# Weight sums one place later, down weights in twelve pieces behind the transposed tiles

**Profile.** The page is one execution under the profiler, slowest core; times in us unless marked ns, Lnnn a source line. Parts: engine busy times, 40 slices in busy tenths (PEclk is TensorE's granted clock), DMA queues, the critical chain, the costliest instruction groups (busy, mean ns, idle before and its releaser), DMA issues.

```text
span 1045.7 us, 17157 instructions; the slowest of 8 cores (1037.7 to 1045.7 us)
## 1 busy us (share of the span) xinstructions
PE 975.6 (93%) x5167; PEld 467.5 (45%) x5167; DVE 563.7 (54%) x991; ACT 470.8 (45%) x787; POOL 233.8 (22%) x238
## 2 busy tenths in 40 slices
PE   8999999999999999979876888999999999999997
PEld 4655444454545454434332333444444444444443
DVE  3243847656566565634845455554586555553333
ACT  3577555656455555423523344443324544443211
POOL 3124502233023330010112233333000333322000
PEclk9999999999999999989997999999999999999999
DMA  9999766444534447466793666645663544420121
GB/s 171 156 127 204 132 126 134 125 103 120 94 105 104 109 100 167 112 120 132 162 192 88 113 121 121 121 81 101 176 197 101 111 81 81 79 44 1 68 84 71
DMA packets 124695, 121.20 MB, mean 116 GB/s; under 512 B 83904, under 2 KB 100416, under 8 KB 121536
## 3 DMA queue, kind: packets, MB, share of 16 engines
q0 software_dynamic: 21648, 50.88, 29.2%
q1 hardware_dynamic: 102816, 69.04, 26.6%
q10 hardware_dynamic: 144, 0.20, 0.1%
HBM read 120.63 MB, written 25.17 MB: 139 GB/s over the span
## 4 chain that ended last, share of the span: by engine, by line
PE 62%; DMA 20%; DVE 6%; issue 4%; SPq 3%; POOL 2%; ACT 2%; DVEq 0%; ACTq 0%; POOLq 0%
PE pb L865 16%; DMA arena<-wgu 15%; PE pb L727 8%; PE pb L794 7%; PE pb L734 4%; PE pb L760 4%; PE pb L674 3%; PE pb L569 3%; PE pb L584 3%; SPq L1682 2%; PE pb L741 2%; PE pb L717 2%; PE pb L499 2%; POOL arena L1648 2%; DMA arena<-xT 2%
## 5 line engine op out<-in xcount | busy, mean ns | idle before, releaser
L794 PE MATMUL pb<-arena 128*128 128x512 f16 x1344 | 296.4, 381 | 37.9 <-DVE arena L1353 23.3
L794 PEld LDWEIGHTS pb<-arena 128*128 128x128 f16 x1344 | 130.6, 98 | 202.4 <-issue 50.1
L865 PE MATMUL pb<-arena 128*128 128x512 f16 (+2 forms) x792 | 166.8, 373 | 0.0
L1648 POOL TENSOR_TENSOR arena<-arena 128x512 f16<-128x512 f16 x72 | 86.2, 1199 | 274.1 <-ACT arena L1085 255.6
L727 PE MATMUL pb<-arena 128*128 128x512 bf16 x512 | 120.8, 379 | 2.4 <-ACT arena L931 2.4
L1624 POOL TENSOR_TENSOR arena<-arena 128x512 f32<-128x512 f32 (+3 forms) x81 | 89.2, 1101 | 150.7 <-ACT arena L996 147.7
L865 PEld LDWEIGHTS pb<-arena 128*128 128x128 f16 x792 | 76.6, 98 | 89.6
L1147 DVE BATCH_NORM_STATS2 st<-arena 128x6 f32<-128x512 f32 x160 | 102.9, 685 | 10.3 <-DVE arena L1268 2.9
L1085 ACT ACTIVATE arena<-arena 128x512 f16<-128x512 f32 x72 | 45.4, 630 | 120.5 <-DVE arena L1353 120.5
L996 ACT ACTIVATE arena<-pb 128x512 bf16<-128x512 f32 (+2 forms) x144 | 78.4, 558 | 30.0 <-PE pb L569 18.2
L914 ACT ACTIVATE rs<-mv,epsc 128x2 f32<-128x2 f32 (+3 forms) x49 | 14.4, 294 | 144.4 <-DVE mv L1379 67.9
(11 more groups left out here) (168 smaller groups left out, 1179.5 us busy)
## 6 DMA issues: line engine op xcount, KB each, us to landing
arena<-wgu POOLq DMA_DIRECT2D x24, 1024.0 KB, 8.5
arena<-x SPq DMA_DIRECT2D x7, 2048.0 KB, 10.7
x2d<-arena SPq DMA_DIRECT2D x32, 256.0 KB, 2.6
y<-arena SPq DMA_DIRECT2D x15, 512.0 KB, 3.0
arena<-xT POOLq DMA_DIRECT2D x6, 1024.0 KB, 25.9
arena<-wdT POOLq DMA_DIRECT2D x12, 512.0 KB, 11.1
od<-arena SPq DMA_DIRECT2D x32, 128.0 KB, 1.8
arena<-od SPq DMA_DIRECT2D x16, 256.0 KB, 5.4
```

Source lines behind the costliest of these rows:

```text
L794: mm = t.matmul(pb[bank][:], w[:, m, ch, :], x[:, ch, :], start=(first and ch == 0), stop=(ch == 3), skip_group_check=not first)
L865: mm = t.matmul(pb[bank][:, 0:hi - lo], hs[h][:, 128 * j:128 * (j + 1)], wd_blk[h // 8][:, h % 8, lo:hi], start=(h == 0), stop=(h == NH - 1))
L1648: g.tensor_tensor(hv, hv, u, OP.mult).then_inc(done, 1)
```

**Timings so far.**

- time, median of 3 runs: 1046.72 us (1045.64 to 1047.81)
- the profiled execution's own time: 1047.05 us
- span of its slowest core (core 5): 1045.7 us
- spans of the eight cores: 1037.7 to 1045.7 us
- busy share PE / DVE / ACT / POOL: 93% / 54% / 45% / 22%
- L794 (`product`, the seven block products): x1344, 296.4 us busy, idle before it 37.9 us
- chain of work that ended last: PE 62%, DMA 20%, of which the gate and up weights (`arena<-wgu`) 15%
- granted clock of TensorE, core 5: 0.62 in 546 to 558 us, 0.83 in 558 to 571 us, 1.00 in the stretches behind them up to 932 us
- first pass of products / second pass (core 5): about 558 to 715 us / about 801 to 955 us

**Reference program.**

```python
# layer 0: causal attention (d_k 128), then a gated low-rank expert block, each + residual and layernorm
x = _layernorm(x + _L0_attn_ref(x, Wq, Wk, Wv, Wo))
x = _layernorm(x + _L0_ffn_ref(x, Wr, A, Bw))
# layer 1: decayed linear attention, then the gated block
x = _layernorm(x + _L1_attn_ref(x, ...))          # x3 in the kernel
def _L1_ffn_ref(x, w_gate, w_up, w_down):         # int32 weights, scale 1/127
    gate = jnp.einsum('bsd,hd->bsh', x, wg)       # hidden 3072
    up = jnp.einsum('bsd,hd->bsh', x, wu)
    h = jax.nn.silu(gate) * up
    return jnp.einsum('bsh,dh->bsd', h, wd)
x = _layernorm(x + _L1_ffn_ref(x, ...))
```

**Patch.** Three things. In a pass, `weight_sums` parts 0 and 1 of pair N + 2 (before: N + 3) stand at the end of pair N, and parts 2 and 3 of pair N + 1 (before: N + 2) stand in the middle of pair N. Ahead of the first pass GpSimd waits until all eight transposed tiles of x3 have landed, and only then requests the third weight slot (`load_raw(2)`, before behind `y3_sb` 8), the first two pieces of the down weights (before four, in front of that slot) and two gathers. The other ten pieces of the down weights follow one in each of the first ten pairs (before: eight pieces in the first eight pairs).

```diff
@@ dve_prog
-                weight_sums(N0 + 2, (0, 1))
                 for N in range(N0, N0 + NPR):
                     n = N - N0
                     last = n == NPR - 1
                     corner(N, Z, snap_w, p_mm[6], sw_sb, c22_sb)
-                    if n + 2 < NPR:
-                        weight_sums(N + 2, (2, 3))
+                    if 0 < n < NPR - 1:
+                        weight_sums(N + 1, (2, 3))
                     v.wait_ge(p_mm[2], 2 * N + 2)
...
                     corner(N, Z, snap_u[N % 2], p_mm[3], su_sb, c21_sb)
                     if not last:
                         corner_11(N + 1)
-                    if n + 3 < NPR:
-                        weight_sums(N + 3, (0, 1))
+                    if n + 2 < NPR:
+                        weight_sums(N + 2, (0, 1))
@@ pool_prog
             gather(3)
             gather(7)
-            r_ring.wait_filled(g, ("Q", 7, 7))
             for i in range(4):
-                load_wd(0, i)
-            g.wait_ge(y3_sb, 8)
+                g.wait_ge(x3T_ld[i], 32)
             load_raw(2)
+            load_wd(0, 0)
+            load_wd(0, 1)
             gather(8)
             gather(9)
...
                         load_raw(N + 3)
-                    if N < 8:
-                        if N == 0:
-                            g.wait_ge(sp_sb, 56)
-                        load_wd(1 + N // 4, N % 4)
+                    if N < 10:
+                        load_wd((N + 2) // 4, (N + 2) % 4)
```

**Effect.** Change in run time: -3.8%.

| | before | after |
|---|---|---|
| time, median | 1046.41 us (4 runs, 1045.64 to 1047.81) | 1006.78 us (4 runs, 1006.47 to 1007.42) |
| span of the slowest core | 1045.7 us (core 5) | 1005.1 us (core 4) |
| spans of the eight cores | 1037.7 to 1045.7 us | 999.8 to 1005.1 us |
| products, first to last start, by core | 412.9 to 419.5 us | 377.0 to 377.1 us |

The ratio is 0.9621 with a 95% interval of [0.9604, 0.9637]: 39.6 us faster. The prediction was 1012.5 us in a range of 1005 to 1025.

What follows compares the result with a forecast made beforehand. The prediction took a loop through memory, 13.2 us a round, to set the pace in both passes of products. Its terms, 21 + 12 + 2 - 1 = 34 us of 1046.7, gave 1012.5 us, range 1005 to 1025 us.

Steps and rivals of the forecast that it cites:

- the loop through the raw weights: Both passes of products: TensorE waits for VectorE's late corner sums; sums one place later open the loop, 21 us saved.
- the forecast's round: Products: 13.2 us, from 8.37 us for raw weights through VectorE's first sum, corner work and GpSimd's multiply to the next request.
- the forecast's 22.2 us: Products: TensorE's waits for VectorE's corner sums, 22.2 us in 17 rounds, of which 21 us were counted as saved.
- The gap ahead of the first pass: Between attention and first pass: down weights hold a transpose, TensorE stands 14.0 us for token sums; 12 us counted as saved.
- The clock: Between attention and first pass: TensorE's clock no longer falls in the gap, 2 us saved.
- The cost of down weights beside the raw loads: First ten pairs: down weights share them with raw loads, 0 to 2 us given back, 1 us counted.

**Why the prediction was right, and where its sizes were off.**

The kernel went from 1046.4 to 1006.8 us, 39.6 us faster; forecast were 34 us and 1012.5 us (1046.7 less 34 is 1012.7; the last step of the sum was 0.2 us off). The measured time lies near the lower end of the range of 1005 to 1025 us, since every term came out a little better than counted. The spans of the part changes below are medians over the cores whose granted clock stayed at 0.98 or more.

**The main cause, the loop through the raw weights: right, undersized.** The forecast said that the first weight sum waited in VectorE's order for a transfer requested one pair earlier, so TensorE got its corner sums late, and that sums one place later would open this loop. With the sums alone moved, the waits on corner sums went to zero in both passes and the spans from 1044.4 to 1020.0 us, 24.4 us of the whole. With the old order and half of each transfer (landing in 5.4 instead of 8.5 us) the waits went to 1.0 us at most and the spans from 1043.6 to 1018.9 us. So it was the time given to the transfer. A pair now takes TensorE's own 12.1 us (131.39 us for 608 matmuls, 56 a pair).

Three details of the forecast's round were loose. The old order left less than a pair between request and use: the weights of pair N + 3 are requested when `p4` of pair N is done, and VectorE wants them ahead of its corner sums on `p7` of pair N + 1 (requested at 842.10 us, first sum at 850.64 us). A step of ScalarE (0.64 us) lies in the round too. And 13.2 us is the round of the second pass (13.0 to 13.4 us), given for both: in the first pass of core 5, beside the down weights, it was 13.2 to 15.2 us. Two transfers of the chain there, kernel before (start us, us, what):

```profile
585.91 10.20 DMA arena<-wgu
601.15 8.80 DMA arena<-wgu
```

The term was 21 us. The waits on core 5 were 23.3 us in 18 rounds; the forecast's 22.2 us came from a stretch up to 930 us, which leaves out the last round, and it counted 1.2 us less than that without a reason given. Besides, each wait costs more than its row says. TensorE of the kernel before, core 5, around one of them (start us, us, operation):

```profile
687.66 4.48 PE L794 MATMUL pb<-arena 128*128 128x512 f16 x20
693.16 2.10 PE L794 MATMUL pb<-arena 128*128 128x512 f16 x9 [1.02 <-DVE arena L1353]
```

In a row of matmuls one starts every 0.216 us, but each is recorded as 0.379 us long, its end being modelled, and the idle time of 1.02 us counts only from that end. So 0.16 us of each wait is recorded as busy time. For 18 waits this is 2.9 us more, so the loop cost about 26.2 us on that core, 5 us more than the term.

**The gap ahead of the first pass: right, undersized, and its cause too narrow.** The forecast said that four pieces of down weights, requested just ahead of the last transposes, held those and with them the token sums. It credited 12 of the 14.0 us; all 14.0 us are saved, as the last tile lands at about 536 us, as forecast, and the token sums end 0.4 us before they are needed. With the requests alone moved, the spans went from 1044.4 to 1030.3 us, 14.1 us less. But with only the four pieces back in their old place, the gap was 3.0 and 6.3 us on the two cores at full clock and the spans 1011.1 us; with only the third slot and two gathers back there was no wait, though every profiled core was at a lower clock, and the spans were 1007.8 us; with all of them back (the sums alone moved) it was 13.6 us and 1020.0 us. It takes both. A slot of 1 MB landed in 8.4 us in the second pass, so four pieces of 0.5 MB are some 17 us of work for the same queue and the slot 8 us more: an estimate of 25 us from 518 us on, and the transpose got free at 543.45 us in the trace (525.46 + 17.99). With the pieces alone it got free at 534.42 us, 9 us sooner.

The views of the DMA show how the backlog holds a transpose (queue: packets, MB, and the time of its packets as a share of 16 engines; packets overlap, so a share can pass 100%). q0 carries GpSimd's requests, q1 those of SP with the transposes. First the kernel before, core 5, from 526 to 536 us (the pieces) and from 536 to 542 us (the slot), then the kernel with the four pieces alone put back, core 0, from 536 to 542 us, then all packets of the kernel after, core 4, from 530 to 536 us, with two whole transposes:

```profile
q0 software_dynamic: 727, 1.46, 100.6%
q1 hardware_dynamic: 721, 0.35, 18.1%
```

```profile
q0 software_dynamic: 110, 0.79, 81.8%
q1 hardware_dynamic: 119, 0.03, 21.5%
```

```profile
q1 hardware_dynamic: 3831, 1.62, 114.7%
...
q0 software_dynamic: 7, 0.01, 0.6%
```

```profile
DMA packets 2428, 1.11 MB, mean 184 GB/s; under 512 B 2144, under 2 KB 2144, under 8 KB 2428
```

While both queues had work, they moved almost the same number of packets, 727 to 721 and 110 to 119, whatever the size. A transpose is over 1,000 packets of under 512 bytes (2,144 such packets for the two after the change), so its pace was set by the other queue's packets: 72 a microsecond beside the pieces (2 KB each), 20 beside the slot (7 KB each, by the two numbers above). With the pieces alone the other queue was empty from 536 us on and the transposes ran through.

The Trainium skill, in "DMA: Bandwidth & Descriptors", section "Queues, rings and completion order", says that each DMA engine takes turns between the queues, a packet at a time. The trace agrees, with these counts, and shows the price: 17.99 instead of 1.3 us for one of the transposes.

**The clock: right.** I had set 2 us for TensorE's clock not falling in the gap. The kernel before, core 5, by stretches (us, PE, PEld, DVE, ACT and POOL busy, granted clock, DMA share, GB/s):

```profile
549.00:555.00 6.00, 0.00 (x0) 0.00 (x0) 3.67 (x5) 0.00 (x0) 0.00 (x0) 0.50 0.84 214
...
558.00:561.00 3.00, 2.89 (x7) 1.02 (x8) 2.24 (x4) 2.40 (x3) 0.49 (x1) 0.50 0.40 114
561.00:564.00 3.00, 3.00 (x12) 1.23 (x11) 0.00 (x0) 0.60 (x1) 0.66 (x1) 0.75 0.16 61
564.00:567.00 3.00, 3.00 (x16) 1.35 (x15) 1.28 (x2) 1.62 (x3) 0.00 (x0) 1.00 0.00 0
```

TensorE was idle from 544 us and fell to the lower of its two levels, 1.2 GHz; when work came at 558 us it ran there for 3 us and half of the next 3: 1.5 + 0.75 = 2.3 us lost. After the change the clock of core 5 stays at 1.00 from 536 to 560 us. No run takes the clock's share apart from the gap's: with the requests alone moved the spans fell by 14.1 us, 2 us less than gap and clock together, while the waits of the loop were up to 1.5 us longer than before.

**The cost of down weights beside the raw loads: 1 us charged, none found.** The forecast gave 0 to 2 us and counted 1. In the first pass the transfers do get slower (9.9 us in the median for a slot over the whole kernel, 8.5 us before), but VectorE waits for none of them, as each has a pair more. The requests of raw and down weights, kernel after, core 4, 530 to 700 us:

```profile
DMA to landing us min/median/max: 9.0/11.8/19.3
```

**The account of core 5.** From its first product's start to its last went 419.5 us before and 377.1 us after, 42.4 us less: 37.3 us of waits (23.3 + 14.0 + 0.5, less 0.5 that stays), 19 times the 0.16 us that a wait's row leaves out (3.1 us) and 2.3 us of clock, 42.7 us in all, 0.3 us more than measured. The stretch from the last product to the end is 85.8 us in both. The metric gained less than this core, since another is now the slowest: all eight take the same 377.0 to 377.1 us for the products, and what is left between them is how late attention ends. Core 4 starts its products at 542.1 us, core 5 at 539.7 us.

**What to carry to other kernels.**

An engine that works in order and waits for a transfer which its own earlier work released closes a loop through memory. It needn't be busy for that: here VectorE worked 7.5 of 13 us and the DMA engines 0.45 of the time. Compare the round of the chain (here 13.2 us) with the busiest engine's own work (12.1 us), and if the first is longer, move the consumer a place later before making anything faster. Bulk loads that aren't needed for many microseconds should be requested behind the short transfers on the critical path, and their sum counts: here 2 MB alone left a gap of 3 to 6 us, 1 MB alone none (at a lower clock; by the spans some 2 us, an estimate), and both together 14 us. A transfer of many small packets suffers most beside one of large packets.

**What was not expected of the hardware.**

VectorE's busy time rose from 563.7 to 583.0 us for the same 991 instructions. 9.0 us of it are in the weight sums, f16 with both inputs in SBUF, which meet GpSimd's multiplies in other places now: before, it was the fourth sum of a pair (30.7 us for 24 on core 5, 16.6 us on core 4 after), now it is the first and second (31.1 and 25.2 us, before 16.6 us each). Where the rest comes from isn't shown. Kernel after, core 4, VectorE and then GpSimd:

```profile
606.47 0.69 DVE L1355 SCALAR_TENSOR_TENSOR arena<-pb,arena 128x512 f32<-128x512 f32 x1 [0.17 <-PE pb L794]
607.08 2.21 DVE L1319 TENSOR_TENSOR arena<-arena 128x1024 f16<-128x1024 f16 x1
609.40 0.69 DVE L1322 TENSOR_TENSOR arena<-arena 128x1024 f16<-128x1024 f16 x1
```

```profile
606.44 2.30 POOL L1647 TENSOR_TENSOR arena<-arena 128x512 f16<-128x512 f16 x2
```

The sum takes 2.21 us where the next takes 0.69 us, and ends 0.55 us after GpSimd's two multiplies (608.74 us). The corner sum before it, which reads one input from a bank of TensorE, runs beside GpSimd in 0.69 us. This costs no time here, since VectorE has slack. The Trainium skill, in "SBUF — State Buffer", section "SBUF: two separate sides", has the rule: a VectorE instruction with two SBUF inputs and a GpSimd instruction that reads SBUF contend for a shared pair of ports, and the one that starts first holds the pair for its whole length while the other is blocked. The trace agrees, with the numbers above; here the sum was held through both multiplies, not only the one that it met.
